# Two-layer graph kernel on eight cores: six of eight logit transposes become DMAs within SBUF, with padded softmax rows, earlier dummy products, another load order and new engine orders

### What is the reference?

```python
# x: (128 graphs, 128 nodes, 256), adj: (128, 128, 128) of 0 and 1, float32
h = jnp.maximum(_layernorm(x, axis=-1), 0.0)
# layer 0
q, k = jnp.split(jnp.einsum('bnd,ed->bne', h, W_qk), 2, axis=-1)
v = jnp.einsum('bnd,ed->bne', h, W_v)
scores = jnp.einsum('bnd,bmd->bnm', q, k) * inv_scale
w = jax.nn.softmax(jnp.sum(scores * adj, axis=-1, keepdims=True), axis=1)
x = x + w * v
# layer 1
X = jnp.maximum(_layernorm(x, axis=-1), 0.0)
Xw = X @ Wv + bv
sj, si = Xw @ aw[:d, 0], Xw @ aw[d:, 0]
e = jax.nn.leaky_relu(sj[:, None, :] + si[:, :, None] + ab[0], negative_slope=0.2)
T = adj * jnp.exp(e);  T = T / (jnp.sum(T, axis=-1, keepdims=True) + 1e-12)
H = 0; Xk = X
for k in range(3):
    H = H + Xk @ Wk[k] + bk[k]
    Xk = jnp.einsum('bij,bjd->bid', T, Xk)
x = x + jax.nn.relu(H)
```

### What does the change do?

1. For pairs 1 to 6 the two transposes of `logits_to_rows` go. SyncE instead sends the column of each graph (128 elements of 4 bytes, one for each partition) to one partition by a DMA, waits for both graphs, and spreads that row (1 KB) over 128 partitions by a second DMA. Pairs 0 and 7 keep the transposes.
2. The transposes that bring softmax weights to columns read 128 rows (126 of them zero) in place of 2; the product that spreads the constants reads 128 rows in place of 1.
3. Dummy products read a tile that VectorE fills first, not the identity that GpSimd makes. There are 7 ahead of the first transposes and 1 between them; before there were 4 ahead and 2 later.
4. The first adjacency is loaded behind the second x and the value weights, and not ahead of them. The first graph half is now handled in the order 0, 1.
5. All bank tables and the orders of TensorE, VectorE, ScalarE and GpSimd are new.

```diff
+    BY_DMA = (1, 2, 3, 4, 5, 6)
-        ones_row, const_row, ... = sb("ones_row", [1, P]), sb("const_row", [1, D + 1]), ...
+        ones_all, const_row, ... = sb("ones_all", [P, P]), sb("const_row", [P, D + 1]), ...
-        wprob = sb("wprob", [G, PAIRS, N])
+        wprob = sb("wprob", [P, PAIRS, N])
+        warm = sb("warm", [P, P])
+        si_row = sb("si_row", [P, PAIRS, G, N])
+        si_kept = sb("si_kept", [1, PAIRS, G, N])
...
+            def send_logits(p):
+                for g in range(G):
+                    sp.wait_ge(p2_saved[g], p + 1)
+                    sp.dma_start(si_kept[0:1, p, g], p2s[:, p % R, g, SI:SI + 1],
+                                 allow_slow_non_contiguous=True).then_inc(si_sent[p], 16)
+
+            def spread_logits(p):
+                sp.wait_ge(si_sent[p], 16 * G)
+                sp.dma_start(si_row[:, p].rearrange("p g n -> p (g n)"),
+                             si_kept[0:1, p].rearrange("o g n -> o (g n)").unsqueeze(1).broadcast_to([1, P, G * N])
+                             ).then_inc(si_in[p], 16)
...
             load_wqk()
-            load_adjt(0)
             load_x_half(1, 0)
             load_x_half(1, 1)
             load_wv()
+            load_adjt(0)
             load_x(2)
...
             load_adjt(7)
+            send_logits(1)
+            spread_logits(1)
+            send_logits(2)
+            spread_logits(2)
+            send_logits(3)
+            spread_logits(3)
+            send_logits(4)
+            send_logits(5)
+            spread_logits(4)
+            spread_logits(5)
+            send_logits(6)
             store_y(0)
+            spread_logits(6)
             store_y(1)
...
@@ leaky_logits(p) on ScalarE
-                act.wait_ge(si_done, p + 1)
+                if p in BY_DMA:
+                    act.wait_ge(si_in[p], 16)
+                else:
+                    act.wait_ge(si_done, rows_made(p))
                 for g in range(G):
-                    last = act.activation(leaky[:, p % R, g], logit_rows(p)[:, g], ACT.Prelu,
+                    last = act.activation(leaky[:, p % R, g], si_row[:, p, g] if p in BY_DMA else logit_rows(p)[:, g], ACT.Prelu,
                                           bias=b1[:, p, g:g + 1], alpha=SLOPE)
...
@@ VectorE, at its start
+            dve.memset(warm[:, :], 1.0).then_inc(blank, 1)
+            dve.memset(wprob[:, :, :], 0.0).then_inc(blank, 1)
+            norm_half(0, 0)
             norm_half(0, 1)
-            norm_half(0, 0)
...
@@ TensorE
             def softmax_to_columns(p):
+                if p == 0:
+                    pe.wait_ge(blank, 2)
                 pe.wait_ge(wprob_ready, p + 1)
-                nc.tensor.transpose(score_cols(p), wprob[:, p], ident[0:G, 0:G]).then_inc(wb_done, 1)
+                nc.tensor.transpose(score_cols(p), wprob[:, p], ident[:, :]).then_inc(wb_done, 1)
...
             def warm_up(n, b):
                 for _ in range(n):
-                    nc.tensor.matmul(banks[:, b, 0:P], ident[:, :], ident[:, :], start=True, stop=True)
+                    nc.tensor.matmul(banks[:, b, 0:P], warm[:, :], warm[:, :], start=True, stop=True)
...
-            pe.wait_ge(consts, 6)
-            warm_up(4, 7)
-            turn_half(0, 1)
+            pe.wait_ge(blank, 1)
+            warm_up(7, 7)
             turn_half(0, 0)
+            warm_up(1, 7)
+            turn_half(0, 1)
+            first_qk(0)
             first_qk(1)
-            first_qk(0)
             turn_half(1, 0)
+            turn_half(1, 1)
+            adjacency_k(0, 0)
             adjacency_k(0, 1)
-            adjacency_k(0, 0)
-            warm_up(2, 7)
             first_v(1)
-            turn_half(1, 1)
             scores_to_rows(0)
...
@@ the last products of TensorE
-            second_hop(7, 1)
-            second_hop(7, 0, h01=(0, 7))
-            first_hop(5, 0)
-            first_weights(7, 1)
-            first_hop(5, 1, u=(0, 7))
-            first_weights(7, 0, h01=(1, 7))
+            first_weights(7, 0, hb=(1, 5))
+            second_hop(7, 0)
+            first_weights(7, 1)
+            first_hop(6, 0)
+            second_hop(7, 1)
             first_hop(6, 1)
-            first_hop(6, 0)
+            first_hop(7, 0)
             first_hop(7, 1)
-            first_hop(7, 0)
```

More of the change, by code:

```diff
@@ L36, in build @@
     BY_GRAPH = 2
[L37 to L48, removed]
+    QKV_BANK = ((2, 3), (2, 1), (5, 0), (2, 3), (5, 1), (0, 4), (3, 6), (7, 5))
+    V_BANK = (0, 6)
+    HALF_BANK = ((0, 1), (4, 5))
+    TURN0_BANK = (None, None, 3, 7, 7, 0, 3, 1)
+    TURN1_BANK = (6, 3, 5, 5, 4, 7, 7, 7)
+    SCORE_BANK = (7, 4, 4, 7, 1, 0, 1, 3)
+    LOGIT_BANK = (6, None, None, None, None, None, None, 4)
+    P2_BANK = ((0, 6), (7, 2), (5, 7), (4, 5), (4, 3), (4, 0), (5, 1), (7, 4))
+    H01_BANK = ((2, 6), (6, 6), (2, 7), (0, 2), (4, 6), (2, 0), (1, 6), (3, 7))
+    S2_BANK = ((2, 4), (4, 0), (1, 5), (3, 2), (1, 4), (0, 5), (2, 5), (4, 2))
+    S1_BANK = ((6, 3), (5, 2), (1, 5), (2, 3), (7, 3), (6, 0), (1, 0), (5, 3))
+    FOLD_BANK, CONST_BANK = 6, 1
+    BY_DMA = (1, 2, 3, 4, 5, 6)
     with ExitStack() as ctx:
@@ L170, in build, with rows_made @@
         alpha_ready = sem("alpha_ready")
+        si_sent, si_in = {p: sem(f"si_sent{p}") for p in BY_DMA}, {p: sem(f"si_in{p}") for p in BY_DMA}
+        def rows_made(p):
+            return sum(q not in BY_DMA for q in range(p + 1))
         h01_done, h01_saved, h0b_ready = sem_g("h01_done"), sem_g("h01_saved"), sem("h0b_ready")
@@ L316, in sum_biases @@
                 pool.wait_ge(bk_part_ready, 1)
-                pool.tensor_tensor(out=const_row[:, 0:D], in0=bk_part[:, :], in1=bk_row[:, 2],
+                pool.tensor_tensor(out=const_row[0:1, 0:D], in0=bk_part[:, :], in1=bk_row[:, 2],
                                    op=ALU.add).then_inc(bk_row_ready, 1)
@@ L335, in _ @@
             deviation0(0)
+            deviation0(1)
             split_w0()
-            deviation0(1)
             sum_biases()
+            deviation0(2)
+            deviation0(3)
+            split_logit_weights()
+            deviation1(0)
             split_w2()
-            deviation0(2)
-            deviation1(0)
-            deviation0(3)
+            deviation0(4)
             split_w01(0)
-            split_logit_weights()
             split_w01(1)
-            deviation0(4)
+            logit_bias(0)
             deviation1(1)
-            logit_bias(0)
             deviation0(5)
+            deviation1(2)
             deviation0(6)
+            deviation1(3)
+            logit_bias(1)
             deviation0(7)
[L352 to L357, removed]
             logit_bias(2)
             logit_bias(3)
+            deviation1(4)
+            add_biases(0)
+            add_biases(1)
+            deviation1(5)
             deviation1(6)
             logit_bias(4)
-            add_biases(1)
+            logit_bias(5)
+            deviation1(7)
+            logit_bias(6)
             add_biases(2)
-            logit_bias(5)
             add_biases(3)
             add_biases(4)
-            logit_bias(6)
-            deviation1(7)
             add_biases(5)
@@ L526, in _ @@
+            save_qkv(3, 0)
+            split_h0(4)
+            save_qkv(3, 1)
             save_constants()
+            save_p2(0, 1)
+            save_p2(0, 0)
             center0(5)
[L528 to L531, removed]
+            softmax_exp(2)
+            center1(1)
             split_h0(5)
-            save_p2(0, 0)
-            save_p2(0, 1)
+            save_h01(0, 1)
+            softmax_exp(3)
+            save_qkv(4, 0)
@@ L535, in _ @@
             save_qkv(4, 1)
-            save_qkv(4, 0)
+            split_h1(1)
+            leaky_logits(0)
             center0(6)
[L538 to L541, removed]
+            save_h01(0, 0)
+            edge_exp(0)
+            save_qkv(5, 1)
+            save_h01(1, 0)
+            center1(2)
             split_h0(6)
-            save_qkv(5, 1)
+            save_p2(1, 1)
+            split_h1(2)
+            softmax_exp(4)
@@ L562, in _ @@
             save_p2(2, 0)
[L563 to L579 removed]
+            save_h01(1, 1)
@@ new lines, in _ @@
+            center0(7)
+            split_h1(3)
+            save_h01(2, 1)
+            save_qkv(6, 0)
+            save_qkv(6, 1)
+            save_p2(2, 1)
+            leaky_logits(1)
+            split_h0(7)
+            edge_exp(1)
+            save_p2(3, 1)
+            softmax_exp(5)
+            save_p2(3, 0)
+            center1(4)
+            save_h01(2, 0)
+            leaky_logits(2)
+            split_h1(4)
+            edge_exp(2)
+            save_qkv(7, 0)
+            save_qkv(7, 1)
@@ L580, in _ @@
+            center1(5)
+            softmax_exp(6)
+            save_p2(4, 1)
+            save_h01(3, 1)
+            split_h1(5)
             leaky_logits(3)
-            center1(5)
             save_p2(4, 0)
             edge_exp(3)
-            save_p2(4, 1)
-            split_h1(5)
```

(263 more changed lines are left out.)

232 lines of the change are left out of this document (72 added, 160 removed).

### Where does the old version spend its time?

One profiled execution on the slowest core, in us unless ns is written; L12 is line 12 of the kernel. 1 busy time (PEld: TensorE's weight loads), 2 busy tenths in 40 slices (PEclk: granted clock), 3 DMA queues, 4 the chain that ended last, 5 costly groups with the idle time before them and its releaser, 6 DMA issues.

```text
span 99.3 us, 1820 instructions; the slowest of 8 cores (96.8 to 99.3 us)
## 1 busy us (share of the span) xinstructions
PE 90.3 (91%) x506; PEld 78.4 (79%) x506; DVE 70.6 (71%) x274; ACT 59.9 (60%) x143; POOL 35.4 (36%) x65
## 2 busy tenths in 40 slices
PE   2583999999999999999999999999999999999920
PEld 2472978997999988998978798988899898888510
DVE  0433738799987678876789436998449797789990
ACT  5032419599896969897793963928669624462200
POOL 3040580919900852019530400363027401604220
PEclk9999999999999999999999999999999999999996
DMA  2489998893000000000000000000001123020334
GB/s 56 125 131 293 291 257 115 125 345 118 0 7 3 0 0 7 0 0 0 0 0 0 0 3 10 0 0 0 0 3 49 56 97 121 18 87 0 143 141 142
DMA packets 5810, 6.81 MB, mean 69 GB/s; under 512 B 805, under 2 KB 4134, under 8 KB 5800
## 3 DMA queue, kind: packets, MB, share of 16 engines
q1 hardware_dynamic: 5800, 6.70, 24.3%
HBM read 4.60 MB, written 2.10 MB: 67 GB/s over the span
## 4 chain that ended last, share of the span: by engine, by line
PE 74%; DVE 7%; DMA 6%; issue 5%; ACT 2%; SPq 2%; POOL 1%; DVEq 1%; ACTq 0%; POOLq 0%
PE banks L939 10%; PE banks L942 10%; PE banks L940 10%; PE banks L948 8%; DMA xs<-x_dram 6%; PE banks L1021 6%; PE banks L1031 5%; PE banks L1087 5%; PE banks L1022 5%; PE banks L1093 3%; PE banks L1041 3%; PE banks L1002 3%; DVE hb L756 2%; DVE xs L763 2%; PE banks L1071 2%
## 5 line engine op out<-in xcount | busy, mean ns | idle before, releaser
L939 PE MATMUL banks<-w_hi,h_hi 128*128 128x258 f32 (+1 forms) x64 | 24.2, 388 | 0.0
L940 PE MATMUL banks<-w_lo,h_hi 128*128 128x258 f32 (+1 forms) x64 | 21.0, 339 | 0.0
L498 ACT ACTIVATE h<-banks,rstd 128x512 f32<-128x512 f32 x16 | 11.0, 687 | 12.0 <-PE banks L942 10.0
L942 PE MATMUL banks<-w_hi,h_lo 128*128 128x258 f32 (+1 forms) x64 | 16.5, 339 | 0.0
L303 POOL TENSOR_TENSOR h<-h,const_all 128x512 f32<-128x512 f32 x8 | 10.2, 1283 | 12.7 <-ACT h L498 12.7
L948 PE MATMUL banks<-ident,xn 128*128 128x128 f32 x64 | 11.3, 296 | 3.0 <-DVE xn L642 3.0
L939 PEld LDWEIGHTS banks<-w_hi,h_hi 128*128 128x128 f32 x64 | 12.1, 189 | 1.3
L940 PEld LDWEIGHTS banks<-w_lo,h_hi 128*128 128x128 f32 x64 | 12.1, 189 | 1.2
L942 PEld LDWEIGHTS banks<-w_hi,h_lo 128*128 128x128 f32 x64 | 10.9, 188 | 1.4
L948 PEld LDWEIGHTS banks<-ident,xn 128*128 128x128 f32 x64 | 7.9, 149 | 4.8 <-DVE xn L642 4.0
L1021 PE MATMUL banks<-w_hi,h_hi 128*128 128x384 f32 x28 | 10.2, 364 | 0.0
(11 more groups left out here) (90 smaller groups left out, 184.5 us busy)
## 6 DMA issues: line engine op xcount, KB each, us to landing
out_dram<-xs SPq DMA_DIRECT2D x7, 256.0 KB, 2.1
xs<-x_dram SPq DMA_DIRECT2D x6, 256.0 KB, 7.5
adjts<-adjt_dram SPq DMA_DIRECT2D x8, 128.0 KB, 6.3
w_f<-w_wk_dram SPq DMA_DIRECT2D x3, 256.0 KB, 5.2
xs<-x_dram SPq DMA_DIRECT2D x4, 128.0 KB, 4.4
w_f<-wv_t_dram SPq DMA_DIRECT2D x1, 256.0 KB, 6.3
wvt_f<-w1v_t_dram SPq DMA_DIRECT2D x1, 256.0 KB, 6.4
out_dram<-xs SPq DMA_DIRECT2D x2, 128.0 KB, 1.9
```

Source lines behind the costliest of these rows:

```text
L498: act.activation(h01[:, p % R, g], banks[:, H01_BANK[p][g]], ACT.Copy, scale=rstd1[:, p, g:g + 1]).then_inc(h01_saved[g], 1)
L939: nc.tensor.matmul(out_, h_hi[:, c, g], w_hi_[:, c], start=c == 0, stop=False)
L940: nc.tensor.matmul(out_, h_hi[:, c, g], w_lo_[:, c], start=False, stop=False)
L942: last = nc.tensor.matmul(out_, h_lo[:, c, g], w_hi_[:, c], start=False, stop=c == C - 1)
```

### How long did it take before?

| | |
|---|---|
| time, median of 3 | 101.48 us (100.7 to 101.49) |
| the profiled execution's own time | 101.09 us |
| its span, slowest core / fastest core | 99.3 us / 96.8 us |
| TensorE matmul busy | 90.3 us (91% of the span), 506 instructions |
| VectorE / ScalarE / GpSimd busy | 70.6 / 59.9 / 35.4 us |
| chain that ended last | PE 74%, DVE 7%, DMA 6%, issue 5%, ACT 2% |

### Faster or slower?

New time over old: 1.082, so slower.

The changed kernel took 109.58 us (median of 4 runs, 108.59 to 110.51) against 101.44 us: ratio 1.082, 95% interval 1.073 to 1.091, or 8.1 us slower. The profiled execution was the longest of the four, at 110.5 us; its span on the slowest core is 108.7 us (102.9 to 108.7 over the eight cores). Ratios here come from undisturbed runs alone, while a median is over all runs, so the two can differ, by 0.2% here and by up to 1.4% further down.

What follows compares the result with a forecast made beforehand. The prediction took TensorE, busy for 90.3 of 99.3 us, to bound the kernel. It summed 101.5 - 1.3 (transposes) - 1.2 (head) - 0.2 (tail) + 0.3 (new waits) = 99.1 us, range 96.9 to 101.6.

Steps and rivals of the forecast that it cites:

- two transfers of about 2 us each: Between the saved column and the leaky logits: each DMA of a pair priced at about 2 us, from a store's 2.1 us.
- 0.3 us for new waits: Allowance added for waits on the DMA pairs at the leaky logits, since the new order was said to leave room.
- The row that was used: The profile entry of a store taking 2.1 us to land, used to price each transfer of a DMA pair.
- The strongest way to the other side: DMAs over 3 us and SyncE's order stop ScalarE at leaky logits; 4 us of TensorE waits, 102.9 us; slower by over 1%: 0.15.
- The other terms: Gains claimed beside the transfers' cost: 1.3 us from logit transposes, 1.2 us from the head, 0.2 us from the tail.
- The head: Start of the kernel: earlier dummy products, earlier second x, two dummies fewer later; 1.2 us gained, possibly 0 or 2.5.
- The 1.3 us of the transposes: TensorE's busy stretch: six pairs of logit transposes taken out, at 0.21 us a pair, 1.3 us gained.
- the 0.2 us of the tail: End of the kernel, from last weight product to store: same parts kept, perhaps 0.2 us gained.

### Why was the prediction wrong?

The prediction was 99.1 us, range 96.9 to 101.6 us, faster by over 1% with a chance of 0.68. The kernel took 109.6 us.

**The main cause.** For six pairs a DMA spreads one row of 1 KB over 128 partitions. All its 128 KB are read out of one partition, and that takes a median of 7.0 us from issue to landing. ScalarE stands 12.1 us in all at the leaky logits, the saves behind them come late, and TensorE, which before had no idle time between 10 and 93 us, is idle for 8.1 us between 50 and 100 us. Changing the source alone, so that every partition reads 1 KB of its own, brought the landing to 2.0 us and the time from 109.6 to 98.3 us.

**The step that failed: two transfers of about 2 us each, by the 2.1 us of a store, and 0.3 us for new waits.** The first transfer of a pair (128 elements of 4 bytes to one partition) does land in a median of 2.4 us (once 3.6 us, beside a spread still under way), but the second takes 7.0 us. The new idle time of TensorE came to 7.6 us, where 0.3 us was allowed. A store of 256 KB reads 128 partitions; the spread reads one. The row that was used had the right order of size and the wrong shape: the term needed was a rate from one source. From the runs, 128 KB out of one partition takes 5.0 us more than 128 KB out of 128, or 4.3 us more where one spread has ended before the next begins (6.3 us, with the same transfers in the order of the kernel before). That is an estimated 26 to 30 GB/s, where the loads of the kernel before reached about 290 GB/s.

**Partition or port.** With the row kept as two halves on partitions 0 and 64, two transfers of 64 KB land in 4.1 us and the kernel takes 100.9 us. With the halves on 0 and 32 the same two transfers leave ScalarE waiting 12.1 us again and the kernel takes 108.2 us. The Trainium skill, in SBUF — State Buffer, section Door 1: The DMA port swizzle, says that 16 ports serve the partitions, that 32 further on is the same port and 64 further on another, and gives 27.2 GB/s for a port. These two runs agree on the partitions: 0 and 32 share the limit, 0 and 64 do not. By that figure 128 KB needs an estimated 4.8 us. The Trainium skill, in SBUF — State Buffer, section The DMA setup-cost knee, gives every transfer a roughly fixed 2 us beside its bytes, which makes an estimated 6.8 us. The traces agree: 6.3 to 7.0 us from one partition, and 2.0 us where the same bytes come from all partitions.

**From the wait to 11 us.** Compared with the run in which each partition read its own row, the slowest core's span is 108.7 against 96.5 us, 12.2 us more (the medians of the times differ by 11.3 us). Idle time between 50 and 100 us explains 8.1 - 0.5 = 7.6 us. The rest comes largely from the clock: between 60 and 70 us and between 80 and 90 us the mean granted clock is 0.83, since TensorE ran part of each at the lower of its two levels, 1.2 in place of 2.4 GHz, behind idle time of 1.4 and 3.0 us. That is an estimated 2 x 10 x (1 - 0.83) = 3.4 us of full rate lost, and 11.0 of the 12.2 us together. TensorE's busy time for the same products, 92.4 against 88.3 us, is 4.1 us longer, which is of that size. Two other idle stretches, of 1.8 and 1.9 us, brought no such loss. The prediction had no term for this: it priced a wait of TensorE at its own length.

**The strongest way to the other side was named, and underpriced.** The prediction said that slow transfers would stop ScalarE at the leaky logits and TensorE at the products behind, and gave 102.9 us with transfers of over 3 us (its own terms add up to 102.8 us). That is the mechanism that ran; its size came from 4 us of waits, where the trace shows 8.1 us of idle time and another 3.4 us lost by the rate. It also named SyncE, which holds a spread back behind the next pair's column. That happened to pair 4: its second column left at 70.4 us and would have landed near 73 us by the median of 2.4 us, but the spread went out at 74.84 us, behind the columns of pair 5. By this estimate about 2 of the 3.3 us that ScalarE waited there come from SyncE's order. With fast transfers that order costs nothing that shows: with the same order and every partition reading its own row, ScalarE did not wait for the transfers and the kernel took 98.3 us. What reordering SyncE would give back with slow spreads was not measured.

**What held.** The other terms added up to 2.7 us gained, for a kernel of 98.8 us without any cost of transfers. With the transfers taken out the changed kernel took 98.8 us, and with transfers that read all partitions 98.3 us, a ratio to the kernel before of 0.967 (0.958 to 0.977). How these gains divide over the parts is only partly shown. The head was given 1.2 us; put alone into the kernel before, with the old order of the first products, it gave 0.7 us (0.1 to 1.4) by the ratio and nothing by the medians, so its gain is not settled. Its early dummy products do reach the full rate, but TensorE then idles 1.8 and 1.0 us for the second x and is back at half rate from 10.3 to about 16 us. The 1.3 us of the transposes and the 0.2 us of the tail were not measured alone.

**The order.** The new order is not at fault but a shield: with the same transfers in the old order the kernel took 129.4 us, ScalarE waiting 32.7 us in all. What the new order lacks is the few microseconds by which 7.0 us exceeds the room it leaves: with the transfers landing in 4.1 us ScalarE still waits 4.6 us in all, with 2.0 us not at all.

### What carries over to other kernels?

Price a DMA by where its bytes come from as well as by how many there are: a broadcast out of one SBUF partition runs at one port's rate, here an estimated 26 to 30 GB/s, so 128 KB cost 6.3 to 7.0 us and not 2.0. If the row must be spread by DMA, keep its parts on partitions that differ by 64, not by 32, or have a product do it (0.2 us a pair here). And allow for more than its own length when a TensorE that is otherwise busy has to wait, as the clock may fall behind the wait: here 7.6 us of idle time came with another 3.4 us, though only two of four idle stretches were followed by a fall.

### What did the runs show of the hardware that was not expected?

- Busy DMA engines need not move much. Between 80 and 90 us of the changed kernel they were busy for 0.67 of the time at 46 GB/s, and for 0.55 at 19 GB/s between 50 and 60 us. With every partition reading its own row the share between 50 and 60 us was 0.11 at 28 GB/s. Here a high share with low GB/s was the mark of a single source port.
- A column of 128 elements of 4 bytes, one in each partition, reaches one partition in a median of 1.9 to 2.4 us; that odd-looking transfer was not the problem.
- The granted clock of the first microseconds cannot be taken at its word. Between 10 and 15 us it reads 1.00 in the kernel before and 0.50 in the changed one, yet in the chain of waits four instructions of 256 columns take 1.71 us in both, which is twice the 0.22 us each of later ones. The distance from start to start shows the level in both.

From the chain of waits of the kernel before (start us, us, what), and then of the changed one:

```profile
12.40 1.71 PE banks L1002 x4
```

```profile
13.72 1.71 PE banks L1046 x4
```
